# A recommendation tower on one core: compares spread among products, two sets of transposes moved, and another order and number format in the tail

**Trace summary.** How to read it: one execution, slowest core, us unless ns; L and a number is a source line. 1 busy time by engine, 2 the same in 40 slices (tenths; PEclk the granted TensorE clock), 3 DMA queues, 4 the chain that set the end, 5 groups by cost and what they waited for, 6 DMA issues and landing times.

```text
span 262.1 us, 4166 instructions
## 1 busy us (share of the span) xinstructions
PE 217.6 (83%) x1648; PEld 138.8 (53%) x1648; DVE 126.9 (48%) x230; ACT 77.7 (30%) x138; POOL 123.1 (47%) x103
## 2 busy tenths in 40 slices
PE   0007254999699993599999999999999999999996
PEld 0007244355455661554555547688555447588882
DVE  0699282983699640664593641036464303500040
ACT  1340353004360341342333155600033224500032
POOL 4788777787899877887777760000000000000000
PEclk9999869599999999689999999999999999579999
DMA  4960504568238589707648100388500005000000
GB/s 138 413 205 6 197 8 119 179 184 221 62 110 239 145 210 255 203 15 218 155 108 242 40 6 3 94 241 235 163 0 3 0 0 164 0 3 0 0 0 0
DMA packets 13835, 30.04 MB, mean 115 GB/s; under 512 B 3914, under 2 KB 6138, under 8 KB 13432
## 3 DMA queue, kind: packets, MB, share of 16 engines
q1 hardware_dynamic: 10596, 28.88, 36.6%
q0 software_dynamic: 3168, 0.82, 2.8%
q10 hardware_dynamic: 52, 0.08, 0.1%
HBM read 10.59 MB, written 0.00 MB: 40 GB/s over the span
## 4 chain that ended last, share of the span: by engine, by line
PE 58%; POOL 30%; issue 7%; DMA 3%; ACT 0%; DVE 0%; DVEq 0%
POOL emb L310 30%; PE bank L638 25%; PE bank L694 14%; PE bank L665 6%; PE bank L649 3%; DMA emb<-tbl,ids_sb 3%; PE bank L616 2%; PE bank L698 2%; PE bank L626 2%; DMA ids_sb<-ids 1%; PE bank L764 1%; PE bank L748 1%; PE bank L750 1%; PE bank L749 1%; PE bank L759 1%
## 5 line engine op out<-in xcount | busy, mean ns | idle before, releaser
L310 POOL DMA_INDIRECT emb<-tbl,ids_sb x99 | 122.9, 1242 | 32.6 <-issue 29.9
L638 PE MATMUL bank<-pairs,w_sb 117*128 117x512 f32 (+1 forms) x224 | 105.4, 619 | 3.5 <-DVE pairs L371 3.5
L638 PEld LDWEIGHTS bank<-pairs,w_sb 117*128 117x128 f32 (+1 forms) x224 | 42.3, 197 | 50.3 <-issue 46.1
L371 DVE TENSOR_TENSOR pairs<-pairs,a_left 117x512 f32<-117x512 f32 x48 | 31.2, 685 | 13.3 <-DMA pairs<-periodic 13.3
L694 PE MATMUL bank<-stage 128*128 128x256 f32 x156 | 36.7, 399 | 0.0
L694 PEld LDWEIGHTS bank<-stage 128*128 128x128 f32 x156 | 31.3, 202 | 6.2 <-issue 1.5
L528 ACT COPY x<-bank 128x512 f32<-128x512 f32 x16 | 9.4, 586 | 84.0 <-PE bank L638 84.0
L383 DVE TENSOR_TENSOR x_diag<-bank,diag 128x312 f32<-128x312 f32 x16 | 7.6, 477 | 42.6 <-PE bank L626 42.6
L679 PE MATMUL bank<-stage,pairs 128*128 128x48 bf16 x168 | 6.9, 212 | 21.1 <-DVE stage L404 21.1
L616 PE MATMUL bank<-ident,emb_wrap 128*120 128x128 f32 x64 | 11.2, 347 | 15.5 <-DVE emb_wrap L350 9.1
L321 ACT COPY stage<-bank 128x320 f32<-128x320 f32 x58 | 20.6, 439 | 9.9 <-PE bank L665 9.9
(11 more groups left out here) (54 smaller groups left out, 147.7 us busy)
## 6 DMA issues: line engine op xcount, KB each, us to landing
pairs<-periodic SPq DMA_DIRECT2D x21, 468.0 KB
stage<-small_ids SPq DMA_DIRECT2D x3, 1216.0 KB, 6.8
a_left<-periodic SPq DMA_DIRECT2D x21, 156.0 KB
b_left<-periodic SPq DMA_DIRECT2D x21, 156.0 KB
emb<-tbl,ids_sb POOLq DMA_INDIRECT x99, 3.0
pairs<-periodic SPq DMA_DIRECT2D x6, 234.0 KB
pairs<-wt SPq DMA_DIRECT2D x2, 512.0 KB, 5.0
stage<-small_tables SPq DMA_DIRECT2D x1, 704.0 KB, 8.1
```

Source lines behind the costliest of these rows:

```text
L310: pool.indirect_dma_start(out=emb[:, t % 2, f, :], out_offset=None, in_=tables[f], in_offset=bass.IndirectOffsetOnAxis(ap=ids_sb[:, t, f:f ...
L371: nc.vector.tensor_tensor(pairs[0:rows, h, Z_SLOT[k], i, :], right, left, ALU.mult).then_inc(s_z[c], 1)
L638: mm = nc.tensor.matmul(ps_x1[n % 2][:, :], w0_sb[0:rows, k, :], pairs[0:rows, h, Z_SLOT[k], i, :], start=k == 0, stop=k == KT - 1)
```

**Timings so far.**

- median of 3 executions: 267.73 us (267.32 to 270.49)
- the profiled execution's own time: 263.89 us
- span of its profile: 262.1 us
- mean granted TensorE clock: 0.941
- busy: PE, PEld, DVE, ACT, POOL: 217.6, 138.8, 126.9, 77.7, 123.1 us
- one chunk of TensorE's work (chunk 6 to chunk 7, 117.74 to 125.96): 8.22 us
- context's first two matmuls, in the chain: 0.86 us
- one single-pass 128x512 matmul in the tail, in the chain: 0.23 us
- chain of waits: PE, POOL, issue, DMA: 58%, 30%, 7%, 3%

**Task.**

```python
e = jnp.stack([tbl_0[ids[:, 0]], ..., tbl_38[ids[:, 38]]], axis=1)      # 512 x 39 x 16
X0 = Xi = e
for W in (W0, W1):                        # W0: 39*39 x 128, W1: 39*128 x 128
    z = jnp.einsum('bmd,bnd->bdmn', X0, Xi).reshape(B, D, -1)
    Xi = jnp.einsum('bdp,po->bod', z, W)
    res.append(Xi)
h = jnp.concatenate([jnp.sum(jnp.concatenate(res, axis=1), axis=-1), dense_ctx], axis=1)
h = jnp.maximum(h @ W_top1 + b_top1, 0.0)
h = jnp.maximum(h @ W_top2 + b_top2, 0.0)
y = h @ W_top3
```

**Change tried.** VectorE's compares for tile two, which stood in two blocks of 8 and 10, stand one to three at a time between the products of chunks 2 and 3. `inputs_t` for tile two stands in chunk 6 and not 5, with the products of chunk 5 ahead of the copies that it needs; for tile three it stands behind 13 of the 39 fields of layer 2's first part and not in chunk 11. The transfer of `w1` is issued after tile two's operands and not tile one's. The context and its weights are stacked three times (96 rows), rounded to the single-pass format with their low parts, and multiplied in one matmul for each output block. Layer 2's second part uses the PSUM place of the first, whose result is copied out, and its fields 0 to 7 are split by tile: those of tile two run between the last transposes, the `g` products and the context, those of tile three later.

```diff
-INPUTS_IN = {2: 1, 5: 2, 11: 3}
+INPUTS_IN = {2: 1, 6: 2}
+LAYER2_AHEAD = 13
+STEP = 32
+TAIL_FIELDS = 8
...
-        ctx_sb = sb("ctx_sb", [CTX + 1, BATCH])
-        wt1_ctx_sb = sb("wt1_ctx_sb", [CTX + 1, H1])
+        ctx_r = sb("ctx_r", [3 * STEP, BATCH], fp32r)
+        wt1_ctx_r = sb("wt1_ctx_r", [3 * STEP, H1], fp32r)
+        ctx_sb, wt1_ctx_sb = (emb[0:3 * STEP, t, :, :].rearrange("p f d -> p (f d)")[:, 0:BATCH] for t in range(2))
...
-        ps_l2 = [ps_x0t[:, BATCH - EARLY:BATCH], ps_in[1][:, 0:BATCH - EARLY]]
+        ps_l2 = ps_x0t[:, BATCH - EARLY:BATCH]
...
-                if t == 1:
+                if t == 2:
                     sp.wait_ge(s_picked[-1], 1)
                     sp.dma_start(w1_sb, w1.rearrange("(m n) o -> n m o", n=CIN)).then_inc(s_w1, 16)
...
-                    sp.dma_start(ctx_sb[:, :], ctx_t).then_inc(s_ctx, 16)
-                    sp.dma_start(wt1_ctx_sb[:, :], wt1_ctx).then_inc(s_ctx, 16)
...
+            sp.wait_ge(s_wrap, WRAPS * TILES)
+            sp.dma_start(ctx_sb, ctx_t).then_inc(s_ctx, 16)
+            sp.dma_start(wt1_ctx_sb, wt1_ctx).then_inc(s_ctx, 16)
...
+            dve.wait_ge(s_ids_16, 3)
             sum_parts(4)
-            products(2, range(4))
+            product(2, 0)
+            compares(2, 0, range(0, 3))
+            product(2, 1)
+            compares(2, 0, range(3, 5))
             wrap_late(1)
-            products(2, range(4, KT))
+            product(2, 2)
+            compares(2, 0, range(5, 8))
+            product(2, 3)
+            for r, k in enumerate(range(4, KT)):
+                product(2, k)
+                compare(2, 1, r)
             diagonal(1)
-            products(3)
-            dve.wait_ge(s_ids_16, 3)
-            compares(2, 0)
+            for k in range(KT):
+                product(3, k)
+                compare(2, 1, KT - 4 + k)
             diagonal(2)
-            compares(2, 1)
+            product(4, 0)
             sum_parts(5)
             sum_parts(6)
-            products(4)
+            products(4, range(1, KT))
             diagonal(3)
+            products(5, range(2))
             sum_parts(7)
-            products(5, range(4))
+            products(5, range(2, KT))
+            diagonal(4)
             wrap_late(2)
-            products(5, range(4, KT))
-            diagonal(4)
...
+            diagonal(N - CHUNKS - 1)
             wrap_late(TILES - 1)
-            diagonal(N - CHUNKS - 1)
             products(N - CHUNKS)
...
+            for n, (dst, src) in enumerate(((ctx_r, ctx_sb), (wt1_ctx_r, wt1_ctx_sb))):
+                rows = slice(STEP, 2 * STEP) if n == 0 else slice(0, STEP)
+                dve.wait_ge(s_ctx_high, n + 1)
+                nc.vector.tensor_tensor(dst[rows, :], src[rows, :], dst[rows, :].bitcast(fp32),
+                                        ALU.subtract).then_inc(s_ctx_r, 1)
             diagonal(N - 1)
...
+                if n == N - CHUNKS:
+                    wrap(TILES - 1)
+                    for q in range(QUARTERS):
+                        periodic_copy(TILES - 1, q)
+                if n == N - CHUNKS:
+                    act.wait_ge(s_l2, 1)
+                    nc.scalar.copy(sum2_early, ps_l2).then_inc(s_l2_early, 1)
                 x1_copy(n)
...
+                if n == N - 2:
+                    act.wait_ge(s_ctx, 32)
+                    nc.scalar.copy(ctx_r[:, :], ctx_sb).then_inc(s_ctx_high, 1)
+                    nc.scalar.copy(wt1_ctx_r[:, :], wt1_ctx_sb).then_inc(s_ctx_high, 1)
...
                 if n == N - CHUNKS:
-                    layer2(0)
+                    pe.wait_ge(s_w1, 16)
...
+                    layer2(0, range(LAYER2_AHEAD))
+                    inputs_t(TILES - 1, n - 2)
+                    tiles_in += 1
+                    layer2(0, range(LAYER2_AHEAD, FIELDS))
...
             x1_transposes(N - 1)
...
+            layer2(1, range(0, 3), 1)
             g_products(N - 2, tiles_in, small)
-            pe.wait_ge(s_ctx, 32)
+            pe.wait_ge(s_ctx_r, 2)
             context(0)
             context(1)
+            layer2(1, range(3, 6), 1)
             g_products(N - 1, tiles_in, small)
             context(2)
+            layer2(1, range(6, TAIL_FIELDS), 1)
             pe.wait_ge(s_g_sb[0], N)
             context(3)
-            layer2(1)
+            for r in range(ROW_TILES):
+                pe.wait_ge(s_g_sb[r], N)
+            layer2(1, range(TAIL_FIELDS), 0)
+            layer2(1, range(TAIL_FIELDS, FIELDS))
```

More of the change, by code:

```diff
@@ L116, in dlrm_tower @@
         y_sb = flat[0:1, 0:BATCH]
+        sum2_early = flat[:, BATCH:BATCH + EARLY]
         spare_size = PAIRS * KT * 2 * COLS
@@ L194, in dlrm_tower @@
         s_ctx = sem("s_ctx")
+        s_ctx_high, s_ctx_r = sem("s_ctx_high"), sem("s_ctx_r")
         s_w0_sum = sem("s_w0_sum")
@@ L214, in dlrm_tower @@
         s_mlp_high, s_mlp_low = sem("s_mlp_high"), sem("s_mlp_low")
-        s_l2 = sem("s_l2")
+        s_l2, s_l2_early = sem("s_l2"), sem("s_l2_early")
         s_sum_high, s_sum_low = sem("s_sum_high"), sem("s_sum_low")
@@ L326, in sum_parts_of @@
         def sum_parts_of(n, part):
-            return sum1[part] if n == 0 else ps_l2[part].rearrange("p (t b) -> p t b", b=TILE)
+            return sum1[part] if n == 0 else (sum2_early, ps_l2)[part].rearrange("p (t b) -> p t b", b=TILE)
         def half_of(sums, n, part):
@@ L586, in sum_highs @@
                 if n == 1:
-                    act.wait_ge(s_l2, part + 1)
+                    act.wait_ge((s_l2_early, s_l2)[part], part + 1)
                 elif part == 1:
@@ L624, in x0_transposes @@
                     pe.wait_ge(s_diag, n)
+                if n >= N - CHUNKS:
+                    pe.wait_ge(s_l2_early, 1)
                 for g in range(GROUPS):
@@ L683, in pick, with layer2 @@
                         last.then_inc(s_picked[q], 1)
-            def layer2(part):
+            def layer2(part, fields, only=None):
                 slots = (slice(0, 2), slice(0, G_SLOTS, 2))[part]
[L687 to L695, removed]
+                out, src = ps_l2.rearrange("p (t b) -> p t b", b=TILE), g_sb[:, slots, :, :]
+                tiles = slice(0, 2) if only is None else slice(only, only + 1)
+                for m in fields:
+                    mm = nc.tensor.matmul(out[:, tiles, :], w1_sb[:, m, :], src[:, tiles, m, :],
+                                          start=m == 0 and only != 0, stop=m == FIELDS - 1)
+                    if m == FIELDS - 1:
+                        mm.then_inc(s_l2, 1)
             def context(j):
-                nc.tensor.matmul(ps_h1[j][:, :], wt1_ctx_sb[:, j * 128:(j + 1) * 128], ctx_sb[:, :],
+                nc.tensor.matmul(ps_h1[j][:, :], wt1_ctx_r[:, j * 128:(j + 1) * 128], ctx_r[:, :],
                                  start=True, stop=False)
@@ L713, in _ @@
                 if n == N - CHUNKS:
-                    layer2(0)
+                    pe.wait_ge(s_w1, 16)
+                    pe.wait_ge(s_diag, n)
+                    for r in range(ROW_TILES):
+                        pe.wait_ge(s_g_sb[r], 2 * CHUNKS)
+                    layer2(0, range(LAYER2_AHEAD))
+                    inputs_t(TILES - 1, n - 2)
+                    tiles_in += 1
+                    layer2(0, range(LAYER2_AHEAD, FIELDS))
                 layer1(n, range(3))
@@ L733, in _ @@
             x1_transposes(N - 1)
+            pe.wait_ge(s_diag, N)
+            pe.wait_ge(s_l2_early, 1)
+            for r in range(ROW_TILES):
+                pe.wait_ge(s_g_sb[r], N - CHUNKS)
+            layer2(1, range(0, 3), 1)
             g_products(N - 2, tiles_in, small)
-            pe.wait_ge(s_ctx, 32)
+            pe.wait_ge(s_ctx_r, 2)
             context(0)
             context(1)
+            layer2(1, range(3, 6), 1)
             g_products(N - 1, tiles_in, small)
             context(2)
+            layer2(1, range(6, TAIL_FIELDS), 1)
             pe.wait_ge(s_g_sb[0], N)
             context(3)
-            layer2(1)
+            for r in range(ROW_TILES):
+                pe.wait_ge(s_g_sb[r], N)
+            layer2(1, range(TAIL_FIELDS), 0)
+            layer2(1, range(TAIL_FIELDS, FIELDS))
             pe.wait_ge(s_mlp_low, 1)
@@ L796 @@
     ids = np.ascontiguousarray(a["ids"][place][:, order])
+    blank = np.zeros((STEP - CTX - 1, BATCH), np.float32)
     arrays |= {
@@ L801 @@
         "w0_pq": w0_pq, "w0_qp": w0_qp,
-        "ctx_t": np.concatenate([a["dense_ctx"].T, np.ones((1, BATCH), np.float32)]),
-        "wt1_ctx": np.concatenate([a["W_top1"][2 * CIN:], a["b_top1"][None]]),
+        "ctx_t": np.tile(np.concatenate([a["dense_ctx"].T, np.ones((1, BATCH), np.float32), blank]), (3, 1)),
+        "wt1_ctx": np.tile(np.concatenate([a["W_top1"][2 * CIN:], a["b_top1"][None], blank]), (3, 1)),
         "w1": w1, "wt1": a["W_top1"],
```

**Estimate beforehand.** From about 45 us TensorE works almost without pause, so its order of work and few waits set the end. Gains 8.6 + 2 + 3.4 + 2 less 2.5 make 13.5 us: 267.7 becomes about 254.0 us, range 249.5 to 259.5.

**After the run.**

| | before | after |
|---|---|---|
| median of 4 executions | 267.52 us (264.98 to 270.49) | 254.16 us (252.07 to 255.68) |
| the profiled execution's own time, its span | 263.89, 262.1 us | 252.07, 250.3 us |
| mean granted TensorE clock in it | 0.941 | 0.973 |
| waits of layer 1's matmuls for products | 3.5 us | 9.6 us |
| waits of the transposes for copied rows, tiles one and two | 9.1 us | 0 |

A forecast was written before the change was run, and what follows sets the result against it.

The forecast's parts named there:

- the sum: Whole kernel: 8.6 + 2 - 2.5 + 3.4 + 2 = 13.5 us gained, so 267.7 becomes about 254 us.
- the two places of gain: TensorE's front, tile two's transposes (6.9 + 1.7) and tile one's wait (about 2); and the tail (3.4 and 2.0 us).
- The context's four matmuls fall from 4.35 to 0.9 us, and the clock gives back 2.0 us in layer 2's second part: Tail: single passes of 0.23 us each replace 0.86 + 3.49, giving 3.4; layer 2's second part at full clock gives 2.0.
- Tile two's transposes, moved behind one more chunk, no longer wait 6.9 us nor run at half clock.: Front: about 8.2 us more work ahead lets them find their rows even if gathers come no earlier; gives 6.9 + 1.7.
- Nothing for gathers freed by spread compares.: Gathers: the prediction added no gain for gathers freed by spreading the compares.
- Tile one's wait of 2.2 us goes.: Tile one's transposes: copies move ahead of two products waiting for transfers, compares fill gaps; about 2 us of 2.18 gained.
- Tile three's operands come too late by about 2.5 us.: Tile three's fifth product: wanted about 14.5 us after the later transposes, not 16.8; a new wait costing about 2.5 us.

**Why the total came out right, and which terms did not.**

The measured 254.16 us is what the sum gave, 254. The direction and the two places of gain were right. The sizes were not all: the sum came out because its errors went both ways.

The main cause of the gain is the tail. With everything ahead of the tail put back as it was, the kernel still ran at a ratio of 0.9731 (0.9668 to 0.9794), against 0.9525 (0.9416 to 0.9634) for the whole change. In the profiles this is 7.1 us: from the last chunk's first transposes to the network's first matmul it took 30.1 us before, and 23.0 both with the whole change and with the tail alone. The front gives the rest, 4.7 us in the profiles.

Point by point:

- *The context's four matmuls fall from 4.35 to 0.9 us, and the clock gives back 2.0 us in layer 2's second part: 5.4 together.* Right in kind, mis-sized: 7.1. The context took 1.32 us for 4.59 (the 4.35 and two short pieces not counted), 3.3 less. Layer 2's second part went from 19.53 to 17.20 us, 2.3 less. Not in the sum were the `g` products between them, which also ran at full clock, 2.12 for 3.34 us, and short waits of 0.3 us that went. The clock, at half from 222 us before the change, stayed full, and the new context was enough for that: with the early fields of layer 2 taken out and the new context kept, the clock was 1.00 throughout and the stretch took 24.0 us. So the early fields give, on top of it, 1.0 us of the 7.1. Whether they would hold the clock by themselves is open. With the old 17-row context put back beside them the profiled execution's clock fell to half and the stretch took 30.5 us; but that was the longest of four executions, 259.81 us, and the three others took 254.06 to 257.17 us at mean granted clocks no lower than the changed kernel's. With both put back and the new front kept nothing was run.
- *Tile two's transposes, moved behind one more chunk, no longer wait 6.9 us nor run at half clock.* The wait and the fallen clock went, and by chunk 6 the changed kernel was 10.5 us ahead. Not all of that is the move's: with the transposes alone put back into chunk 5 the kernel took 251.9 us, nothing more. In its profiled execution rows copied at 103.2 us were there when TensorE came, at 105.0 and so 4 us later than before the change. With the compares in blocks too, TensorE came at 103.8 and waited 2.0 us and not 6.9, for rows copied at 105.2. So rows some 2 to 4 us earlier than the 107.1 of before, and a TensorE that came later, did part of the work.
- *Nothing for gathers freed by spread compares.* Right against the kernel before, where the last gather of tile two ended at 101.4 us, and with the change at 101.3; what came earlier was the landing of its rows. Tile three's last gather even ended later, at 162.7 for 155.9 us. But the spread kept this from being worse: with the compares back in two blocks, GpSimd's longest stall grew from 9.5 to 12.5 us, tile three's last gather ended at 167.6 us, its transposes waited 3.5 us, and the last chunk began at 216.4, as late as before the change. In the time this was 255.3 for 254.2 us, which the scatter of the executions covers.
- *Tile one's wait of 2.2 us goes.* This step failed. The transposes no longer waited, but a product stood behind the same late rows in VectorE's program order, and TensorE waited 3.1 us for that product. By chunk 2 only 0.1 us was won, by chunk 4 0.8. The profiled execution was a lucky one here: in the profiles of all six experiments that kept these copies where the change has them, that wait was 3.2 to 4.2 us, the transposes behind it took 2.6 to 3.6 us and not 1.9, and chunk 2 began at 76.6 to 79.4 us, later than the 74.5 of before.
- *Tile three's operands come too late by about 2.5 us.* The mechanism was right, and the waits shown in chunk 12 add up to 2.5 us, with its fifth product at 183.60 us and TensorE's last wait ending at 184.35. The lead shrank by more, 3.5 us between chunks 8 and 12. The sum counted this move of tile three's transposes as a cost alone. It also hid a wait: its rows were being copied at 164.07 us and the transposes began at 164.65, while their old place would have come at about 153 us (an estimate: chunk 11's layer 1 began at 150.6, and 2.7 us of it stood ahead of that place before the change).
- *Not in the sum:* the same wait for tile two. Transposes one chunk later leave one chunk less for its operands, and the lead shrank by 2.3 us up to chunk 8. With the transposes back in chunk 5 these waits were gone.

Put together, the two profiles show 4.7 us in the front, where the terms said 8.1, and 7.1 in the tail, where they said 5.4: 11.8 us for 13.5. That the medians differ by 13.4, all but the sum, is in part luck: the profiled execution of the kernel before, 263.89 us, was shorter than each of its four others. Not settled is what the moved transfer of `w1`, and two small ones moved with it, are worth. With `w1` put back alone nothing was lost (252.7 us), but there the last gather had already ended when it was issued.

**What to carry to other kernels.**

Moving a consumer later hides a wait for its input and shortens the time for what it feeds by as much: add both before counting the gain. A slow matmul can cost more than its own length when it stands where the granted clock falls; here the context itself saved 3.3 us and the stretch around it 7.1, so look at the clock over the stretch behind it. And where several queues stand behind one late transfer, a step taken out of one of them often only shows the next.

**What the runs showed of the hardware.**

GpSimd's long gathers lie where VectorE hardly pauses. Before the change one gather took 13.13 us from 70.96 us, in a stretch of VectorE's work without a gap from 69.1 to 86.4; most others took 0.94. In the changed kernel three of the four longest are these:

```profile
72.11 9.46 POOL L319 DMA_INDIRECT emb<-tbl,ids_sb  x1 [0.30 <-issue]
...
107.98 4.89 POOL L319 DMA_INDIRECT emb<-tbl,ids_sb  x1 [0.30 <-issue]
...
130.39 8.30 POOL L319 DMA_INDIRECT emb<-tbl,ids_sb  x1 [0.31 <-issue]
```

They last until 81.57, 112.87 and 138.69 us, and VectorE's work ran from 66.9 to 83.0, from 102.6 to 112.1 and, with one gap of 0.14 us, from 128.6 to 139.9. (One of 5.96 us lasts until 97.54; there VectorE's work ran from 89.8 to 97.1.) The last two need no compare. Under the 4.89 us VectorE did only products of two SBUF operands:

```profile
107.77 0.67 DVE L380 TENSOR_TENSOR pairs<-periodic,a_left 117x512 f32<-117x512 f32 x1
108.37 1.88 DVE L380 TENSOR_TENSOR pairs<-pairs,a_left 117x512 f32<-117x512 f32 x3
110.18 0.68 DVE L380 TENSOR_TENSOR pairs<-periodic,b_left 117x512 f32<-117x512 f32 x1
110.78 1.28 DVE L380 TENSOR_TENSOR pairs<-pairs,b_left 117x512 f32<-117x512 f32 x2
```

So the products can stall a gather without compares. The compares bear on it too: the longest stall was 12.5 to 13.1 us in the four profiles with tile two's compares in blocks, and 8.4 to 9.7 in the five with them spread, so spreading shortened the stall and did not end it. Unbroken work of VectorE is not enough for a stall, though: from 102.83 to 107.67 us four gathers took 0.94 to 1.04 us while VectorE worked without a gap from 102.6 on. What starts a stall, and what ends it, is not shown. The Trainium skill, in "SBUF — State Buffer", section "Who interferes with whom", says that a VectorE instruction with two SBUF inputs contends with a GpSimd instruction that reads SBUF; the 4.89 us gather under products alone agrees, if the gather reads its indices from SBUF as its program form says (`emb<-tbl,ids_sb`). The four gathers of usual length just named, beside products of the same kind, do not show it.

The clock fell before the change with TensorE shown busy for 1.30 of 1.30 us and 4.29 of 4.40 us just ahead of it, its work there being in part products of 32 rows and the context of 17.

The split matmuls of 128 columns cost half of those of 256: 16 of them took 1.79 us (0.67 + 0.67 + 0.45), 0.112 us each, against 17.07 us for 78 wide ones, 0.219 each. The loads of their weights did not show in that time.
